# A four-layer graph network: the bias of the last product carried by table column 3, and eps of the first phase added by VectorE

## What was changed

The bias of the last product, centred like the weights, is loaded into all 128 partitions (`b_second`). In `edges4`, the copy of the sums from PSUM, which ScalarE did with a scale, is now a scale and add of `b_second` on VectorE (`scale_sums`), first in VectorE's period, for the pair 5 behind. The row of nodes without edges carries the bias too, and the correction of segments that cross a tile subtracts it once. In `nodes`, `multiply_pair(3, ...)` has no bias matmul per tile any more. In the first phase, eps is added to the variance by VectorE (four times an iteration) in place of GpSimd.

```diff
@@ first phase, GpSimd @@
-                pool.wait_ge(x_aggregated.sem, x_aggregated.at("first", i, end - 1))
-                nc.gpsimd.tensor_tensor(x_var[:, c:d], x_moments[:, c:d, 1], eps_w[:, 0:d - c],
-                                        ALU.add).then_inc(x_eps_in.sem, 1)
                 pool.wait_ge(*of_batch(x_eps_in, i, b))
@@ edges4, ScalarE @@
                     silu_of_edges("edges4", p)
-                p = edge_pair(i, q, 2)
-                if p is not None:
-                    copy_sums("edges4", p)
@@ nodes, TensorE @@
-                    multiply_pair(3, p, W_av1, pre_ready, 2)
+                    multiply_pair(3, p, W_av1, pre_ready)
@@ end of edges4, TensorE @@
+                if k == 3:
+                    pe.wait_ge(bias_off, 1)
@@ VectorE @@
+            v.tensor_copy(none_row[:, 3 * D:4 * D], b_second[0:1, :])
...
+            def x_add_eps(i, b):
+
+                k, end = BATCHES[b]
+                c, d = 2 * k, 2 * end
+                dve.wait_ge(x_aggregated.sem, x_aggregated.at("first", i, end - 1))
+                dve.wait_ge(*of_batch(x_powered, i, b, 1))
+                v.tensor_scalar(x_var[:, c:d], x_moments[:, c:d, 1], EPS, None, ALU.add).then_inc(x_eps_in.sem, 1)
...
                     x_measure(p)
+                    if p[2] in (3, 6, 10, 13):
+                        x_add_eps(i, (3, 6, 10, 13).index(p[2]))
...
+            def scale_sums(ph, p):
+
+                i, back, place = p
+                a = 2 * place
+                if place in (0, HALF // 2):
+                    dve.wait_ge(*of_half(table_stored, ph, p, 1))
+                dve.wait_ge(*of_edge(summed, ph, p))
+                for t in range(2):
+                    g = a + t
+                    last = v.scalar_tensor_tensor(sums[:, g, :], sum_bank[place % 2][:, t * D:t * D + D],
+                                                  rec_now[:, g, R_C3:R_C3 + 1], b_second[:, :], ALU.mult, ALU.add)
+                last.then_inc(sums_copied.sem, 1)
...
             def edges4_period(i, q):
+                p = edge_pair(i, q, 5)
+                if p is not None:
+                    scale_sums("edges4", p)
                 p = edge_pair(i, q, 2)
                 if p is not None:
                     add_to_relu("edges4", p)
@@ mend, VectorE @@
+                if k == 3:
+                    dve.wait_ge(tails_loaded, 16 * k + 16)
+                    v.tensor_tensor(tails[0:TILES, :], tails[0:TILES, :], b_second[0:TILES, :],
+                                    ALU.subtract).then_inc(bias_off, 1)
```

More of the change, by code:

```diff
@@ L139, in gnn_stack @@
         beta_last = sb("beta_last", [P, D])
+        b_second = sb("b_second", [P, D])
         none_row = sb("none_row", [1, 4 * D])
@@ L278, in gnn_stack @@
         rstd_l = sb("rstd_l", [P, NG])
-        EDGE_LOADS, WEIGHT_LOADS = 6, 26
+        EDGE_LOADS, WEIGHT_LOADS = 6, 27
         DVE_ZEROS, DVE_EDGE_F, DVE_READY = 1, 5, 15
@@ L370, in gnn_stack @@
         carried, mended, ends_scattered = sem("carried"), sem("mended"), sem("ends_scattered")
-        mend_step = sem("mend_step")
+        mend_step, bias_off = sem("mend_step"), sem("bias_off")
         PER_PAIR = [0, 0, 0, 0, N]
@@ L528, in _ @@
                                  ins[name].rearrange("(a n) -> a n", a=1)).then_inc(s_ld_w, 16)
-            for name, to in (("L2_gnn_b", b_sum), ("L3_gnn_g1", g_last), ("L3_gnn_beta1", beta_last)):
+            for name, to in (("L2_gnn_b", b_sum), ("L3_gnn_g1", g_last), ("L3_gnn_beta1", beta_last),
+                             ("L3_gnn_b1", b_second)):
                 sp.dma_start(to[:, :], ins[name].rearrange("(a n) -> a n", a=1)
@@ L1179, in copy_sums @@
                     act.wait_ge(*of_edge(summed, ph, p))
-                if ph in ("edges3", "edges4"):
+                if ph == "edges3":
                     for t in range(2):
@@ L1954, in _ @@
             centred = [W_av0[:, 0, :], W_av0[:, 1, :], W_av1[:, 0, :], W_av1[:, 1, :],
-                       b_three[:, 1, :], b_three[:, 2, :]]
+                       b_three[:, 1, :], b_second[:, :]]
             for n, w in enumerate(centred[:-1]):
```

## The computation

```python
edge_index = jnp.stack([src, dst])
h = jnp.maximum(_layernorm(x), 0.0)
x = x + _L0_gnn_ref(h, edge_weight, src, dst)          # a masked 256x256 product
h = jnp.maximum(_layernorm(x), 0.0)
x = x + _L1_gnn_ref(h, ...)                            # weighted GCN sum, then a two-layer head
h = jnp.maximum(_layernorm(x), 0.0)
x = x + _L2_gnn_ref(h, ...)                            # normalised sum, product, leaky relu
h = jnp.maximum(_layernorm(x), 0.0)
x = x + _L3_gnn_ref(h, ...)                            # two of the layers below

def _gnn_layer(x, row, col, W, b, g, beta):
    agg = segment_sum(x[col], row)
    deg = maximum(segment_sum(1, row), 1.0)[:, None]
    h = (x + agg / deg) @ W.T + b
    hn = (h - mean(h)) * rsqrt(var(h) + EPS) * g + beta
    return silu(hn)
```

## The kernel as it stood

| what | value |
|---|---|
| time, median of 3 | 3948.72 us (3945.4 to 3952.03) |
| profiled execution | 3950.71 us, span 3948.9 us |
| busy share of the span | PE 88%, PEld 71%, DVE 73%, ACT 62%, POOL 64% |
| stretch 1760 to 1950 us (`edges4`) | PE busy 185.46 of 190 us, DVE 106.23, clock of TensorE 1.00 of full |
| stretch 2100 to 3900 us (`nodes`) | PE busy 1715.93 of 1800 us, DVE 1442.03, clock 0.98 |
| stretch 1450 to 1700 us (`edges3`) | PE busy 135.19 of 250 us, DVE 130.69, clock 0.54 |

### Profiler output for the unedited kernel

One profiled execution on the slowest core, in us unless ns is written; L12 is line 12 of the kernel. 1 busy time (PEld: TensorE's weight loads), 2 busy tenths in 40 slices (PEclk: granted clock), 3 DMA queues, 4 the chain that ended last, 5 costly groups with the idle time before them and its releaser, 6 DMA issues.

```text
span 3948.9 us, 74665 instructions
## 1 busy us (share of the span) xinstructions
PE 3482.7 (88%) x18571; PEld 2800.9 (71%) x18571; DVE 2870.9 (73%) x8719; ACT 2464.7 (62%) x5983; POOL 2542.4 (64%) x4055
## 2 busy tenths in 40 slices
PE   7995899996689976679969999999999999999998
PEld 6774677774478863358857777777878777777876
DVE  8998676765656656645548777877878787878887
ACT  6774566663456644434447777777777776777776
POOL 3443777876744437645547777777777777777775
PEclk9997999996689985589989999999999999999999
DMA  8200666666645548844434444454444544444442
GB/s 336 95 0 22 197 207 206 209 198 189 225 149 184 191 158 238 243 124 138 127 136 156 170 157 165 160 175 150 160 175 146 172 153 165 163 173 154 166 166 101
DMA packets 246996, 651.66 MB, mean 165 GB/s; under 512 B 48511, under 2 KB 113847, under 8 KB 230552
## 3 DMA queue, kind: packets, MB, share of 16 engines
q1 hardware_dynamic: 161880, 392.03, 28.3%
q0 software_dynamic: 85056, 258.98, 22.0%
HBM read 403.94 MB, written 246.96 MB: 165 GB/s over the span
## 4 chain that ended last, share of the span: by engine, by line
DMA 21%; issue 20%; PE 19%; POOL 17%; DVE 16%; ACT 3%; DVEq 1%; POOLq 1%; SPq 0%; ACTq 0%
DMA got<-table,node_now 13%; DMA got<-table,idx_now 5%; PE bank L1555 4%; PE bank L1698 4%; POOL left L785 3%; POOL got L953 3%; POOL rstd L968 3%; PE bank L1368 2%; DVE left L2406 2%; DVE W_mask L1863 2%; POOL rec_sorted L795 2%; PE bank L1518 1%; PE bank L1531 1%; PE bank L1686 1%; POOL shift L976 1%
## 5 line engine op out<-in xcount | busy, mean ns | idle before, releaser
L1698 PE MATMUL bank<-W_av,turned 128*128 128x256 f32 x3136 | 819.8, 391 | 2.1 <-DVE pre L2417 1.6
L1698 PEld LDWEIGHTS bank<-W_av,turned 128*128 128x128 f32 x3136 | 560.5, 195 | 121.2 <-issue 12.5
L953 POOL DMA_INDIRECT got<-table,node_now x392 | 467.3, 1192 | 114.6 <-issue 112.1
L854 POOL DMA_INDIRECT got<-table,idx_now x294 | 325.5, 1107 | 158.6 <-issue 74.0
L1686 PE MATMUL bank<-ident,left 128*128 128x128 f32 x2352 | 319.1, 282 | 104.5 <-DVE left L2385 79.7
L1725 PE MATMUL bank<-W_head,hidden 128*128 128x256 f32 x1568 | 393.1, 380 | 4.4 <-ACT hidden L1267 4.4
L1469 PE MATMUL bank<-W_mask,rows 128*128 128x256 f32 x1568 | 380.3, 386 | 0.0
L1686 PEld LDWEIGHTS bank<-ident,left 128*128 128x128 f32 x2352 | 267.1, 144 | 158.6 <-DVE left L2385 80.0
L1712 PE MATMUL bank<-turned,W_gcn 128*128 128x256 f32 x1568 | 372.9, 381 | 1.4 <-ACT turned L1248 1.4
L1248 ACT ACTIVATE turned<-bank 128x512 f32<-128x512 f32 x392 | 232.7, 594 | 150.6 <-PE bank L1686 150.3
L1712 PEld LDWEIGHTS bank<-turned,W_gcn 128*128 128x128 f32 x1568 | 283.7, 191 | 55.7 <-ACT turned L1248 2.0
(11 more groups left out here) (259 smaller groups left out, 8765.0 us busy)
## 6 DMA issues: line engine op xcount, KB each, us to landing
got<-in_x SPq DMA_DIRECT2D x196, 256.0 KB, 2.9
table<-skip SPq DMA_DIRECT2D x7, 5376.0 KB, 38.3
out<-got SPq DMA_DIRECT2D x28, 1024.0 KB
table<-got SPq DMA_DIRECT2D x28, 1024.0 KB, 5.5
rows<-out SPq DMA_DIRECT2D x28, 1024.0 KB, 6.4
out<-pre SPq DMA_DIRECT2D x28, 1024.0 KB
out<-got SPq DMA_DIRECT2D x28, 768.0 KB
table<-got SPq DMA_DIRECT2D x28, 768.0 KB, 4.1
```

The lines of the kernel that those rows point to most:

```text
L854: nc.gpsimd.indirect_dma_start(rows[:, g, :] if ph == "edges1" else got_e[:, g, :], None, out if ph == "edges1" else cells, bass.IndirectO ...
L953: nc.gpsimd.indirect_dma_start(got[:, g, :], None, table, bass.IndirectOffsetOnAxis(ap=node_now[:, g, N_LAST:N_LAST + 1].bitcast(I32), axi ...
L1698: last = pe.matmul(o, turned[:, 2 * place + t, c * P:(c + 1) * P], weight[:, c, :], start=(c == 0), stop=(c == 1 and bias is None))
```

## Timing with the edit

Run time went up by 2.9%.

The kernel after takes 4064.27 us (median of 4, 4057.71 to 4068.65) beside 3949.93 us before: a ratio of 1.029, 95% interval 1.0272 to 1.0307. That is 114 us slower. The profiled execution took 4068.65 us, with a span of 4066.9 us.

A forecast was written before the change was run, and what follows sets the result against it. The prediction took TensorE to bound `nodes` and a closed loop of measuring, normalising and product to set `edges4`'s period. Sum: 3949 - 40 + 147 + 40 = 4096 us; predicted 4095, range 4035 to 4160.

The forecast's parts named there:

- The first term: In `edges4`: scaling first in VectorE's period lengthens the loop by about 3.0 us a period, 147 us slower.
- The loop in `edges4`: In `edges4`: TensorE's turn and sum, the scalings and `add_to_relu` join the closed loop; about 3.0 us a period, 147 us.
- TensorE as the bound of `nodes`: In `nodes`: TensorE, busy 1715.93 of 1800 us, sets the time; removing two bias matmuls a pair wins 40 us.
- waits at group boundaries: In `nodes`: these waits may keep a little of the 43 us saved on TensorE, so 40 us counted.
- The clock in `edges4`: In `edges4`: TensorE idles about 3 us of 8.7, so its clock may fall part of the time; 40 to 60 us, guessed.
- Eps on VectorE: In the first phase: eps moves some 0.2 us operations between engines with slack; worth nothing.

## Afterwards

### Why the total was right and two of its terms were wrong

The forecast of 4095 us, slower, holds 4064.27 in its range, by 147 us forecast as lost in `edges4`, 40 us as won in `nodes`, and 40 for a slower clock. The first term, the main one, came true; the other two did not. That their errors, 36 us one way and 40 the other, cancelled is luck. The main cause of the loss is that the scaling of the sums stands first in VectorE's period: with the same work moved to the end of the period, `edges4` took 315.7 us where the kernel after takes 447.7.

**The loop in `edges4`: right, and the main cause.** The forecast was that scaling the sum first in VectorE's period draws TensorE's turn and sum into the loop that sets the period, and lengthens it by about 3.0 us, 147 us over 49 pairs. The period went from 5.68 to 8.51 us, and the pass from 318.9 to 447.7 us: +128.8. The sum of messages starts at 1902.88; the scaling starts 1.07 us later, as forecast (0.87 and 0.2 of handover); scaling and `add_to_relu` with the record picks take 1.54 until the measuring starts at 1905.49, forecast at 1.75. The term was mis-sized by 18 us. The periods grew by 2.83 us, not 3.0, which makes 136 us over the 48 from the first of the 49 measurings to the last. Before, five of these periods took 6.7 to 7.3 us in place of 5.68, 6 us in all that the pass after does not have, and the first and the last periods after are shorter than 8.51. From the first measuring to the last it is 406.5 us, where it was 278.5. With the same scaling moved to the end of VectorE's period, the pass took 315.7 us and the kernel 3929.61: the place of the operation, not its 0.88 us of work, cost the 130 us. The Trainium skill states, in "TensorE: Matmul & The Clock Gate", section "Architectural detail: the array is 16× 32×32, not 1× 128×128", that VectorE and ScalarE work through their queues strictly first in, first out. The trace agrees for VectorE: `add_to_relu` needs nothing of the scaling, and still starts 0.79 us behind it, after the 3.28 us for which the scaling waited.

**TensorE as the bound of `nodes`: wrong.** The step was to read "busy 1715.93 of 1800 us" as the bound, and so to count 0.11 us of each of 392 removed matmuls as time of the kernel. The matmuls did cost 0.11 us of TensorE each, but with them alone left out of the kernel before, it took 3947.44 us beside 3950.27 (ratio 1.0005, 0.9993 to 1.0016). The 4.0 us by which `nodes` became shorter in the profile of after are less than the 7 us by which the same code varies between two profiles. With four more a pair left out of the kernel after, it took 4064.55 beside 4064.27. What holds the pass is the landing of the two gathered table tiles of each pair: VectorE waited 237.1 us for them before and 240.8 after. With the gathers issued one period earlier, and the work unchanged, the kernel before took 3835.75 us, 112 less. Even then, with TensorE shown busy for 1496.76 of 1500 us, the matmuls were worth nothing (3838.1 without them). In that kernel without the matmuls GpSimd, which issues the gathers and takes the powers, waited for no other engine in its 9.08 us a pair; that it sets them was not tested.

Two signs stood in the profile of before. VectorE's `add_skip`, which waits for the gather, has 237 us of idle time ahead of it in the pass, and TensorE's own waits (61.8 of 92 us) named `add_gathered`, VectorE's addition of a gathered column, which comes right behind `add_skip` in VectorE's order; the forecast passed over them as "waits at group boundaries" that keep a little. And a period in which TensorE waited for nobody ran from the product that starts at 3013.07 to the same product at 3022.04, 8.97 us, 63 us for a group of seven, while a group took 68.1 (median). So TensorE needs 92% of the time of a group by its starts, and the rest is room for another bound. The Trainium skill says in "Perfetto Trace Analysis", section "Tensor Engine Instruction (MATMUL, LD_WEIGHTS)", that TensorE's end times are estimated and not observed. The trace fits that: a bias matmul is shown 0.27 us long and the next one starts 0.11 us after it. So the starts, 92%, are the better measure here than the busy share of 95%.

**The clock in `edges4`: wrong.** 40 to 60 us were added, as a guess, for a clock that falls when TensorE idles 3 of 8.7 us. It idled 1.57 and 0.83 us in each period of 8.51, and the granted clock was 1.00 (2.4 GHz) from 1740 to 2080 us. The guess was taken from the pass before (clock 0.54), in which TensorE was busy 135 of 250 us.

**Eps on VectorE: forecast as nothing, and its phase became some 14 us shorter.** The step was that 0.2 us operations move between engines with slack. The first phase ends at 884.5 to 886.3 us in the four kernels that have the edit, and at 899.4 to 901.2 in the four that lack it. TensorE's waits for ScalarE in it fell from 47.9 to 39.5 us; GpSimd no longer adds eps ahead of its power. The next stretch, up to `edges4`, took 801.7 to 810.9 us with the edit and 799.2 to 804.4 without, so some of it may be given back there. The eps edit was not run by itself, and the same four kernels also load and prepare the bias in that phase, so the cause of the 14 us stays open.

The sum as measured: -14.0 + 7.2 + 128.8 - 4.0 = 118.0 us, the difference of the two profiled spans. As far as the stages show, moving the bias into a table column would not have paid by itself: with the scaling in the harmless place, 3929.61 us is 20.7 us below before, and in the profiles, 13.0 us apart, the first phase is 13.8 us shorter, `edges4` 3.2 shorter and `nodes` 3 longer, which is within its scatter.

The cause inside a group of `nodes` is not fully resolved. Of its seven pairs the fifth and the seventh take 12.3 and 11.8 us before (medians, from one `add_skip` to the next), the others 8.1 to 9.7. Ahead of these two `add_skip` waits longest, 4.0 and 2.3 us. They fall where the bulk loads and stores of rows go out (in one group SyncE issues them from 3060.94 us on, and GpSimd the fifth pair's gathers at 3060.79 and 3062.65), but no run moved those transfers.

### What to carry to other kernels

Where each engine works through a fixed order, an operation that takes another engine's newest result belongs behind everything that this engine's next step still needs; the same 0.88 us cost 130 us in the first place of the period and nothing in the last. Before work is taken from an engine for gain, ask which wait ends last in that pass: an engine that is 95% busy by the profile may still be waiting, and two matmuls a pair, and then four more, could be taken from it for nothing. A gather for whose landing an engine waits is worth issuing a period earlier where its buffer and its index allow it; here that gave 112 us.

### What the runs showed of the hardware

- TensorE kept its granted clock of 1.00 (2.4 GHz) over 340 us of `edges4` after, although it stood idle 1.57 and 0.83 us in every 8.51 us.
- The gather of 128 rows of 4 KB took 1.0 to 1.6 us of GpSimd's time. In the kernel before it landed 4.5 to 5.5 us after its start for the second, third, fourth and sixth pair of a group, and 4.9 and 7.8 us for the two gathers of the last pair (medians; the trace has no landing for the first and the fifth pair).
- Taking 6 of 6 bias matmuls a pair out of `nodes` left its time as it was (1931.0 us, where the kernel before took 1926.9), while TensorE's waits grew from 92 to 159 us.
- With the gathers issued earlier, TensorE was shown busy for 1496.76 of 1500 us, and the kernel was no faster with 0.22 us less of matmuls a pair (3838.1 us beside 3835.75).
